# Packing the second layer's steps into fewer pairs, with three rotating PSUM banks in place of four, and a reordered tail

## The chip, the cores and the metric

The kernel runs on one core of a Trainium2 chip. The metric is the device time in microseconds of one execution, as a median over runs. The engines are PE (TensorE, matrix products), DVE (VectorE), ACT (ScalarE), POOL (GpSimd) and SP (which issues the DMAs). Each works through its own queue in order, and they meet through semaphores.

## The reference

Four batches of 512 tokens, each a vector of 128, go through two transformer layers with a layer normalisation after every residual sum:

```python
x = ln(x + attn0(x))    # rotary softmax attention, 16 heads of 8
x = ln(x + ffn0(x))     # 16 experts, grouped top-4 of 16, plus a shared expert
x = ln(x + attn1(x))    # linear attention: features elu(x R) + 1, 32 per head
x = ln(x + ffn1(x))     # x W + b, plus 8 low-rank experts, top-2
# attn1, per head, with q', k' the features of q and k:
kv = sum_s k'[s] v[s];  k_sum = sum_s k'[s]
out[s] = q'[s] kv / max(q'[s] k_sum, 1e-6)
```

## The kernel before

All data is fp32 (the softmax scores are split into bf16 parts). The softmax attention of all batches comes first, up to about 269 us. Then comes the **expert loop** of 36 pairs: for batch b, 8 pairs of experts and one shared pair (`PAIRS` is 9, the shared pair is the ninth). In pair i PE issues the gate product and the up product (line 833, 128x512 each), then the first step of the list `beside[i]`, then the down product of pair i-1 (line 820), then the other steps of the list. ACT takes tanh of the gate (line 986), DVE makes the hidden tile from gate, up and the routing weight (three operations, lines 1325 and 1027), and the down product of pair i needs that tile.

The lists `beside[i]` hold the **second layer** of an earlier batch, spread over the pairs by the table `steps`: (pair offset, step, part). One batch's chain is: `chunk` (residual sum of the experts' output and its statistics), `norm1` (POOL raises the variance to -1/2, DVE normalises in four rows, line 1071), `x2T` (PE transposes, ACT copies), `kp`, `qp`, `V` (projections), `K` and `Q` (features: four PSUM tiles each, on PE at lines 705 and 720), `KV` (730), `KT` (734), `O` in two halves (739), `AT` (682), `Y1` (685), `norm2`, `x3T` (689), `lg` and `la` (743, 746), `ghT` (749), `Y2` with the base product (754, 586), `norm3`, store. For a feature tile of batches 0 to 2 ACT reads the PSUM tile twice (exp, and +1, lines 929/930 for K, 942/943 for Q) into a buffer of two, and DVE combines them (1224, 1246). So ACT may start tile i only after DVE has taken tile i-2. After KT DVE builds `KVB`, the masked right-hand side of O.

A program decides the **PSUM banks**: each step takes a bank, and before writing it PE waits until the last user's tile has been read out (`wait_free`). Gate products are all in bank 0, up products alternate between 2 and 3. The second layer's steps take the banks 6, 7, 4, 1 in turn, in the order of the lists. Bank 7 also holds the steps of the kind `x2T`.

After the last down product comes the **tail**, an order written by hand, `layer2`: what is left of batches 1 and 2, and batch 3's whole second layer. Its banks come from `tail_bank`. There `one` adds 1 to the feature banks by a product, so that batch 3's features need one ACT read for two banks. `flush` lets DVE finish the statistics and normalisations it holds back in a list (`urgent`), `advance` takes some steps of them, and `root` and `scale` are the two halves of a normalisation: POOL's power, and the moment when DVE takes the rows into its list. `WARM` is a number of dummy bf16 products (line 761) ahead of a step.

The loop's DVE work that is not a step itself (statistics, normalisations, the routing `route`, the gates `lora_gates`) is drawn in pieces by `step(n)` behind the other operations.

## Time and profile before

| what | us |
|---|---|
| median of 3 runs (lowest, highest) | 479.54 (478.46, 482.11) |
| profiled execution, its time | 478.46 |
| its span, first to last instruction | 476.4 |
| outside the span | 2.06 |
| expert loop, first gate product to last down product | 269.5 to 424.1 |
| tail, up to the end of the span | 52.3 |
| granted TensorE clock, mean over the span | 0.982 |

The span is what the timeline covers; the time of an execution is 2.06 us more. A granted clock of 1.00 is the upper of TensorE's two levels (2.4 GHz), 0.50 the lower (1.2 GHz).

### The profile page before, as it was taken

What the parts mean: (1) busy time and instruction counts of PE and PEld (TensorE: products, weight loads), DVE (VectorE), ACT (ScalarE), POOL (GpSimd) and SP (SyncE); (2) the same over time, 40 slices, a digit from 0 to 9 for tenths busy, and PEclk for the clock granted to TensorE, in tenths of its full rate; (3) what the DMA queues carried; (4) which work ended last, traced back from release to release, by engine and by line L of the source; (5) the groups of instructions that cost most, each with busy time, mean ns of one, the idle gap of its engine ahead of it and who ended that gap; (6) DMA issues with size and microseconds to landing.
All of it is one profiled execution on the core that took longest, in us unless ns stands there. A gap on an engine that the chain in (4) does not pass through costs nothing. (4 is left out here: it accounts for less than half of the span.)

```text
span 476.4 us, 8304 instructions
## 1 busy us (share of the span) xinstructions
PE 440.1 (92%) x3049; PEld 223.3 (47%) x3085; DVE 374.5 (79%) x1000; ACT 233.6 (49%) x324; POOL 104.9 (22%) x103
## 2 busy tenths in 40 slices
PE   8789979999999999999799999998999999998783
PEld 3333323333432334333243456665766675675772
DVE  6299887889689888987986298869786897887466
ACT  2405646666676665675468612336335623634220
POOL 9891070800637000200002000210020022003012
PEclk9999989999999999999999999999999999999788
DMA  5765433122432024331003222321122112000001
GB/s 160 247 172 200 101 97 112 56 78 75 123 119 96 19 72 122 113 116 31 1 24 77 35 69 88 83 72 46 45 76 59 45 37 95 3 1 23 1 1 44
DMA packets 24867, 36.19 MB, mean 76 GB/s; under 512 B 2678, under 2 KB 16246, under 8 KB 24822
## 3 DMA queue, kind: packets, MB, share of 16 engines
q1 hardware_dynamic: 24828, 35.67, 25.8%
q8 instruction: 24, 0.39, 0.4%
q14 instruction: 15, 0.12, 0.1%
HBM read 23.94 MB, written 11.53 MB: 74 GB/s over the span
## 5 line engine op out<-in xcount | busy, mean ns | idle before, releaser
L1156 DVE TENSOR_REDUCE negmax<-psum 128x1 f32<-128x512 f32 x256 | 169.8, 688 | 36.5 <-PE psum L541 36.3
L854 ACT ACTIVATE probs<-psum 128x1024 f32<-128x1024 f32 x128 | 127.6, 1023 | 61.2 <-PE psum L557 55.2
L541 PE MATMUL psum<-KS,QS 125*128 125x512 bf16 x256 | 98.9, 387 | 8.3 <-DVE negmax L1156 4.7
L576 PE MATMUL psum<-probs,VA 128*32 128x256 f32 x1024 | 81.0, 392 | 0.4 <-ACT probs L854 0.4
L557 PE MATMUL psum<-QS,KS 128*128 128x512 bf16 x226 | 69.9, 382 | 2.4 <-ACT probs L854 0.4
L833 PE MATMUL psum<-xT,late 128*128 128x512 f32 x144 | 68.5, 598 | 1.4 <-DVE QS L1325 1.4
L541 PEld LDWEIGHTS psum<-KS,QS 125*128 125x128 bf16 x256 | 24.6, 96 | 82.7 <-DVE negmax L1156 38.5
L463 POOL TENSOR_SCALAR var<-mv 128x4 f32<-128x4 f32 x16 | 3.6, 227 | 246.2 <-DVE mv L1063 246.1
L986 ACT ACTIVATE QS<-psum 128x512 f32<-128x512 f32 x36 | 21.6, 599 | 50.6 <-PE psum L833 50.6
L820 PEld LDWEIGHTS psum<-late,QS 128*128 128x128 f32 x288 | 35.7, 191 | 14.2 <-issue 10.8
L1325 DVE SCALAR_TENSOR_TENSOR QS<-QS,psum 128x512 f32<-128x512 f32 x36 | 24.5, 679 | 20.9 <-ACT QS L986 20.9
L820 PE MATMUL psum<-late,QS 128*128 128x128 f32 x288 | 39.5, 280 | 0.2 <-DVE QS L1027 0.2
L576 PEld LDWEIGHTS psum<-probs,VA 128*32 128x32 f32 x1024 | 20.8, 108 | 38.7 <-issue 27.8
L833 PEld LDWEIGHTS psum<-xT,late 128*128 128x128 f32 x144 | 24.6, 191 | 19.5 <-issue 17.0
L557 PEld LDWEIGHTS psum<-QS,KS 128*128 128x128 bf16 x256 | 23.4, 99 | 20.5 <-issue 3.3
L441 POOL TENSOR_TENSOR rot<-rot,early 128x512 f32<-128x512 f32 x12 | 15.3, 1274 | 74.4 <-ACT rot L877 72.5
L761 PE MATMUL psum<-warm_in 128*128 128x512 bf16 x105 | 29.8, 401 | 1.6 <-POOL warm_in L495 1.5
L441 POOL TENSOR_TENSOR res<-res,late 128x512 f32<-128x512 f32 x12 | 14.4, 1197 | 42.0 <-ACT xT L896 42.0
L1027 DVE TENSOR_TENSOR QS<-QS,cw 128x512 f32<-128x512 f32 x32 | 22.9, 717 | 0.5
L1027 DVE TENSOR_TENSOR QS<-QS,psum 128x512 f32<-128x512 f32 x32 | 21.8, 682 | 1.3
L896 ACT ACTIVATE xT<-psum 128x512 f32<-128x512 f32 x12 | 7.2, 600 | 27.4 <-PE psum L689 27.4
L761 PEld LDWEIGHTS psum<-warm_in 128*128 128x128 bf16 x109 | 11.1, 102 | 14.3 <-issue 3.1
(146 smaller groups left out, 546.9 us busy)
## 6 DMA issues: line engine op xcount, KB each, us to landing
stack_dram<-parts SPq DMA_DIRECT2D x24, 384.0 KB, 3.6
cw<-w_dram SPq DMA_DIRECT2D x32, 256.0 KB, 3.2
KS<-stack_dram SPq DMA_DIRECT2D x16, 288.0 KB
QS<-stack_dram SPq DMA_DIRECT2D x16, 288.0 KB
late<-in_late SPq DMA_DIRECT2D x6, 330.5 KB, 4.6
res<-in_x SPq DMA_DIRECT2D x4, 256.0 KB, 3.6
w_dram<-wT SPq DMA_DIRECT2D x4, 256.0 KB, 4.3
out_y<-KS SPq DMA_DIRECT2D x4, 256.0 KB, 2.4
```

What stands on the lines that cost most here:

```text
L441: return nc.gpsimd.tensor_tensor(out=o, in0=a, in1=b, op=op)
L541: mm(sm_bank(u)[:, :], QS[b % 2][0:KROW, h, qt * P:(qt + 1) * P], KS[b % 2][0:KROW, h, :], start=True, stop=True).then_inc(sm_full, 1)
L557: last_ = mm(ps[2 * hf + j][:, :], KS[b % 2][0:KROW + 3, h, kt * P:(kt + 1) * P], QS[b % 2][0:KROW + 3, h, :], start=True, stop=True)
L576: last_ = mm(ps[6][32 * j:32 * j + 32, q], VA[b % 2][:, kt, h, :], probs[:, n % 2, j, q], start=(kt == 0 and half == 0), stop=(kt == NT - ...
L761: mm(bank[:, :], warm_in[:, 0:P], warm_in[:, :], start=True, stop=True)
L820: last_ = mm(bank_of(u)[:, t * D:(t + 1) * D], hid[:, i % 3, t * P:(t + 1) * P], w2, start=(p == 0 and t == 0), stop=(p == EP and t == NT ...
L833: mm(bank_of(u)[:, :], wt, xT[:, b * T:(b + 1) * T], start=True, stop=True).then_inc(fullness(u), 1)
L854: fn(probs[:, n % 2, 2 * hf:2 * hf + 2, :], psum[:, 2 * hf:2 * hf + 2, :], ACT.Exp, scale=float(DH) ** -0.5).then_inc(exp_done, 1)
L986: fn(gate_s[:, i % 2, :], bank_of(u)[:, :], ACT.Tanh, scale=0.5).then_inc(tanh_done, 1)
L1027: return V.tensor_tensor(out=o, in0=a, in1=b, op=op)
L1156: V.tensor_reduce(out=negmax[:, G % 4, i:i + 1], in_=sm_bank(u)[:, :], axis=X, op=ALU.max, negate=True).then_inc(sm_free, 1)
L1325: V.scalar_tensor_tensor(out=h_, in0=h_, scalar=1.0, in1=bank_of(g)[:, :], op0=ALU.add, op1=ALU.mult)\
```

## The change

The table `steps` is packed: K0 to K3 all in pair 5 of a batch's chain, Q0 to Q3 in pair 6, KV in 7, KT and both halves of O in 8 (before 9), AT, Y1 and norm2 a pair earlier, norm3 in 17 (before 18). So batch 2's O and batch 1's norm3 are now inside the loop. The gate products alternate between banks 0 and 1, the other steps rotate over 6, 7, 4; `la` has bank 7, and `lg` is always in bank 6 and sets the rotation on to 7. The tail is a new order with new banks. In it `root`/`scale` are gone, each normalisation is one step (`norm1`, `norm2`, `norm3`) and is put at the head of DVE's list for batch 3's tail. For batch 3, `qp` is biased by DVE in place of ACT. The dummy products are 6, 5, 5 in place of 2, 8, 8.

```diff
-WARM = {("x2T", 3): 2, ("x3T", 3): 8, ("ghT", 3): 8}
+WARM = {("x2T", 3): 6, ("x3T", 3): 5, ("ghT", 3): 5}
...
-            uses[0].append(("gate_e", i, 0))
+            uses[i % 2].append(("gate_e", i, 0))
...
+                elif kind == "la":
+                    bank = 7
...
-                    swap = (swap + 1) % 4
-                    bank = (6, 7, 4, 1)[swap]
+                    swap = (swap + 1) % 3
+                    bank = (6, 7, 4)[swap]
+                    if kind == "lg":
+                        bank, swap = 6, 1
...
-                if kind == "qp":
+                if kind == "qp" and a != last:
...
-                    urgent.append(normalise(int(kind[4:] or 0), a))
-                if kind == "scale":
-                    urgent.append(normalise(m, a))
+                    first = a == last and kind != "norm"
+                    urgent.insert(0 if first else len(urgent), normalise(int(kind[4:] or 0), a))
+                if kind == "qp" and a == last:
+                    wait_full(dve, u)
+                    wait_full(dve, ("Q", a - 1, 3))
+                    V.tensor_scalar(qT, bank_of(u)[:, :], c_["bq_col"], None, ALU.add).then_inc(qT_done, 1)
```

Three places show what moves. The first is PE in pairs 32 and 33 (705 is K of batch 2, 720 its Q, 743 and 746 are lg and la of batch 1, 820 a down product, 833 gate and up). Before:

```order
L705 MATMUL psum<-late,probs 128x256 x4
L820 MATMUL psum<-late,QS 128x128 x4
L833 MATMUL psum<-xT,late 128x512 x2
L720 MATMUL psum<-probs,late 128x512 x2
L820 MATMUL psum<-late,QS 128x128 x4
L730 MATMUL psum<-KS,VK 17x64 x32
L749 MATMUL psum<-early,KS 128x128 x4
L833 MATMUL psum<-xT,late 128x512 x2
```

And now, from K0 on:

```order
L705 MATMUL psum<-late,probs 128x256 x4
L820 MATMUL psum<-late,QS 128x128 x4
L705 MATMUL psum<-late,probs 128x256 x4
L743 MATMUL psum<-late,xT 128x8 x4
L746 MATMUL psum<-late,xT 128x128 x4
L833 MATMUL psum<-xT,late 128x512 x2
L720 MATMUL psum<-probs,late 128x512 x2
L820 MATMUL psum<-late,QS 128x128 x4
L720 MATMUL psum<-probs,late 128x512 x2
L833 MATMUL psum<-xT,late 128x512 x2
```

K2/K3 come one down product behind K0/K1, with lg directly behind them, and both halves of Q stand in pair 33.

The second place is PE at the end of the loop (833 is pair 35's gate and up, 734 is KT of batch 2, 739 its O, 586 and 754 are Y2 of batch 1, 594 is `one`). Before:

```order
L820 MATMUL psum<-late,QS 128x128 x4
L734 MATMUL psum<-early,kvt 128x128
L586 MATMUL psum<-late,xT 128x128 x4
L754 MATMUL psum<-late,KS 128x128 x4
L820 MATMUL psum<-late,QS 128x128 x4
L739 MATMUL psum<-KVB,QS 128x36 x16
L594 MATMUL psum<-share_b,ones_b 128x512 x4
L761 MATMUL psum<-warm_in 128x512 x2
L689 MATMUL psum<-early,res 128x128 x4
```

And now:

```order
L833 MATMUL psum<-xT,late 128x512 x2
L734 MATMUL psum<-early,kvt 128x128
L820 MATMUL psum<-late,QS 128x128 x4
L739 MATMUL psum<-KVB,QS 128x36 x16
L586 MATMUL psum<-late,xT 128x128 x4
L754 MATMUL psum<-late,KS 128x128 x4
L820 MATMUL psum<-late,QS 128x128 x4
L594 MATMUL psum<-share_b,ones_b 128x512 x4
L682 MATMUL psum<-early,attn 128x128 x4
L685 MATMUL psum<-late,attnT 128x128 x4
L761 MATMUL psum<-warm_in 128x512 x6
L689 MATMUL psum<-early,res 128x128 x4
```

O stands behind the down product of pair 34, inside the loop, and AT and Y1 of batch 2 come before the transpose x2T of batch 3 (689).

The third place is DVE behind the last expert product (z is a residual sum, 1071 on KS a norm3, 1071 on res a norm1 or norm2). Before:

```order
L1027 TENSOR_TENSOR KVB<-psum,late 128x4x4
L1027 TENSOR_TENSOR KVB<-psum,late 128x4x32
L1027 TENSOR_TENSOR z<-psum,res 128x512 x2
L1058 BN_STATS stats<-z 128x6 x4
L1063 BN_AGGR mv<-stats 128x2 x4
L1058 BN_STATS stats<-z 128x6 x4
L1063 BN_AGGR mv<-stats 128x2 x4
L1269 TENSOR_SCALAR rt<-psum 128x32
L1270 RECIPROCAL rt<-rt 128x32
L1027 TENSOR_TENSOR attn<-psum,rt 128x256
L1071 TENSOR_SCALAR res<-z,mv,rstd 128x128 x4
```

And now:

```order
L1027 TENSOR_TENSOR z<-psum,res 128x512
L1058 BN_STATS stats<-z 128x6 x4
L1063 BN_AGGR mv<-stats 128x2 x4
L1027 TENSOR_TENSOR z<-psum,res 128x512
L1071 TENSOR_SCALAR KS<-z,mv,rstd 128x128 x4
L1058 BN_STATS stats<-z 128x6 x4
L1063 BN_AGGR mv<-stats 128x2 x4
L1027 TENSOR_TENSOR z<-psum,res 128x512
L1058 BN_STATS stats<-z 128x6 x4
L1063 BN_AGGR mv<-stats 128x2 x4
L1071 TENSOR_SCALAR res<-z,mv,rstd 128x128 x4
```

Norm1 of batch 3 (1071 on res) stood behind two sums with their statistics; now it is behind three sums, three sets of statistics and norm3 of batch 1.

## Rows read from the trace of the kernel before

**Rows 1.** The page, first part: busy us, share of the span, instructions, by engine

```profile
PE 440.1 (92%) x3049; PEld 223.3 (47%) x3085; DVE 374.5 (79%) x1000; ACT 233.6 (49%) x324; POOL 104.9 (22%) x103
```

**Rows 2.** One stretch of the loop: busy us by engine (PE, PEld, DVE, ACT, POOL), PEclk

```profile
380.00:400.00 20.00, 20.00 (x115) 14.45 (x114) 18.26 (x59) 4.87 (x8) 4.86 (x7) 1.00 0.17 53
```

**Rows 3.** Timeline of PE, 402 to 410: start, us, line, [idle before]

```profile
402.48 1.88 PE L833 MATMUL psum<-xT,late 128*128 128x512 f32 x4
404.29 1.13 PE L705 MATMUL psum<-late,probs 64*128 64x256 f32 x8
405.35 1.16 PE L820 MATMUL psum<-late,QS 128*128 128x128 f32 x8
406.35 0.96 PE L743 MATMUL psum<-late,xT 128*128 128x8 f32 x8
...
408.13 1.88 PE L833 MATMUL psum<-xT,late 128*128 128x512 f32 x4
```

**Rows 4.** Timeline of ACT, the same stretch

```profile
405.45 0.60 ACT L929 ACTIVATE KS<-psum 128x512 f32<-128x512 f32 x1 [1.32 <-PE psum L705]
405.95 0.68 ACT L930 ACTIVATE probs<-psum,plus 128x512 f32<-128x512 f32 x1
406.52 0.60 ACT L929 ACTIVATE KS<-psum 128x512 f32<-128x512 f32 x1
407.00 0.70 ACT L930 ACTIVATE probs<-psum,plus 128x512 f32<-128x512 f32 x1
```

**Rows 5.** Timeline of DVE, pairs 14 and 33

```profile
325.33 0.68 DVE L1224 SCALAR_TENSOR_TENSOR KS<-KS,probs 128x512 f32<-128x512 f32 x1
...
410.01 0.69 DVE L1325 SCALAR_TENSOR_TENSOR QS<-QS,psum 128x512 f32<-128x512 f32 x1 [1.27 <-ACT QS L986]
...
413.47 0.66 DVE L1224 SCALAR_TENSOR_TENSOR KS<-KS,probs 128x512 f32<-128x512 f32 x1
...
415.48 0.68 DVE L1325 SCALAR_TENSOR_TENSOR QS<-QS,psum 128x512 f32<-128x512 f32 x1
```

**Rows 6.** Timeline of PE, two waits in the loop

```profile
327.31 1.98 PE L833 MATMUL psum<-xT,late 128*128 128x512 f32 x4 [1.42 <-DVE QS L1325]
...
401.99 0.66 PE L689 MATMUL psum<-early,res 128*128 128x128 f32 x4 [0.69 <-DVE res L1071]
```

**Rows 7.** Timeline of PE, end of the loop and x2T

```profile
424.13 3.66 PE L739 MATMUL psum<-KVB,QS 128*128 128x36 f32 x32
427.84 0.81 PE L594 MATMUL psum<-share_b,ones_b 128*128 128x512 bf16 x3
...
430.25 0.66 PE L689 MATMUL psum<-early,res 128*128 128x128 f32 x4 [1.17 <-DVE res L1071]
```

**Rows 8.** Timeline of DVE, the first statistics of the tail

```profile
424.94 0.86 DVE L1058 BATCH_NORM_STATS2 stats<-z 128x6 f32<-128x128 f32 x4
...
427.23 0.38 DVE L1063 BATCH_NORM_AGGREGATE mv<-stats 128x2 f32<-128x6 f32 x4
...
429.08 1.11 DVE L1071 TENSOR_SCALAR res<-z,mv,rstd 128x128 f32<-128x128 f32 x4 [0.55 <-POOL rstd L441]
```

**Rows 9.** Timeline of PE, batch 3's O, Y1 and x3T

```profile
443.86 5.42 PE L739 MATMUL psum<-KVB,QS 128*128 128x36 f32 x32 [1.18 <-DVE KVB L1027]
...
452.88 2.06 PE L685 MATMUL psum<-late,attnT 128*128 128x128 f32 x8
...
459.78 0.66 PE L689 MATMUL psum<-early,res 128*128 128x128 f32 x4 [0.81 <-DVE res L1071]
```

**Rows 10.** Stretches: busy us by engine, then PEclk, DMA share, GB/s; and a wait

```profile
63.50:66.50 3.00, 2.78 (x12) 0.64 (x12) 2.15 (x4) 1.26 (x2) 2.83 (x3) 0.50 0.30 62
424.00:444.00 20.00, 15.90 (x162) 10.70 (x162) 15.98 (x50) 6.98 (x9) 4.85 (x7) 1.00 0.05 14
445.50:455.50 10.00, 9.77 (x47) 9.37 (x47) 2.85 (x9) 1.42 (x3) 1.09 (x1) 0.51 0.00 0
...
63.21 0.22 PE L675 MATMUL psum<-identb,maxq 128*48 128x128 bf16 x1 [1.91 <-DVE maxq L1027]
```

More of the change, by code:

```diff
@@ L217, in program @@
             beside[at].append((kind, b, i))
-        steps = ((0, "chunk", 0), (1, "norm1", 0), (3, "x2T", 0), (4, "kp", 0), (4, "qp", 0), (5, "K", 0),
[3 rows of a table removed]
+        steps = ((0, "chunk", 0), (1, "norm1", 0), (3, "x2T", 0), (4, "kp", 0), (4, "qp", 0), (4, "V", 0), (5, "K", 0),
[3 rows of a table added]
         for n in reversed(range(NB)):
@@ L226, in program @@
         del beside[NB * PAIRS:]
-        layer2 = [("chunk", 3, 0), ("root", 3, 1), ("flush", 3, 0), ("O", 2, 0), ("scale", 3, 1), ("flush", 3, 1), ("O", 2, 1),
[4 rows of a table removed]
-                  ("base", 2, 0), ("advance", 2, 4), ("scale", 3, 2), ("x3T", 3, 0), ("ghT", 2, 0), ("lg", 3, 0), ("la", 3, 0),
-                  ("base", 3, 0), ("advance", 3, 40), ("Y2", 2, 0), ("flush", 2, 2), ("root", 2, 3), ("ghT", 3, 0),
-                  ("Y2", 3, 0), ("flush", 3, 3), ("root", 3, 3), ("scale", 2, 3), ("scale", 3, 3)]
-        tail_bank = {("O", 2): 6, ("x2T", 3): 4, ("AT", 2): 5, ("kp", 3): 6, ("Y1", 2): 7, ("qp", 3): 4, ("V", 3): 5,
-                     ("KV", 3): 4, ("KT", 3): 5, ("O", 3): 0, ("x3T", 2): 4, ("lg", 2): 5, ("la", 2): 6, ("AT", 3): 7,
-                     ("Y1", 3): 2, ("ghT", 2): 3, ("x3T", 3): 4, ("base", 2): 5, ("lg", 3): 6, ("la", 3): 7, ("base", 3): 0,
-                     ("ghT", 3): 1}
+        layer2 = [("chunk", 3, 0), ("flush", 3, 0), ("one", 3, 0), ("AT", 2, 0), ("Y1", 2, 0), ("norm1", 3, 0), ("x2T", 3, 0),
[5 rows of a table added]
+        tail_bank = {("AT", 2): 6, ("Y1", 2): 4, ("x2T", 3): 7, ("kp", 3): 6, ("qp", 3): 4, ("V", 3): 7,
+                     ("KV", 3): 2, ("x3T", 2): 3, ("KT", 3): 0, ("lg", 2): 1, ("la", 2): 2, ("O", 3): 4, ("ghT", 2): 3,
+                     ("AT", 3): 6, ("Y1", 3): 7, ("base", 2): 0, ("x3T", 3): 6, ("lg", 3): 4, ("la", 3): 5, ("base", 3): 1,
+                     ("ghT", 3): 3}
         crowded = {s for one in beside for s in one}
@@ L250, in program @@
             uses[5].append(("y_e", b, 0))
-        rotating = ("kp", "qp", "K", "Q", "V", "KV", "KT", "O", "AT", "Y1", "x3T", "lg", "la", "ghT", "Y2")
+        rotating = ("kp", "qp", "K", "Q", "V", "KV", "KT", "O", "AT", "Y1", "x3T", "lg", "ghT", "Y2")
         swap = 0
@@ L257, in program @@
                         for i in range(4):
-                            uses[(2, 3, 0, 1, 6, 7, 2, 3)[4 * c + i]].append(("KQ"[c], b, i))
+                            uses[(2, 3, 0, 1, 4, 5, 6, 7)[4 * c + i]].append(("KQ"[c], b, i))
                     elif kind == "base":
@@ L477, in beside_pool @@
                     deviation(0, a)
-                if kind == "root":
-                    deviation(m, a)
                 if kind == "norm1":
@@ L609, in beside_pe @@
                 if kind in ("norm", "norm1", "norm2", "norm3", "chunk", "load", "split", "store", "late", "res", "maxq", "dev", "flush",
-                            "advance", "root", "scale"):
+                            "advance"):
                     return
```

15 rows, old and new, of tables (layer2, steps) are left out of this document.

## The prediction

> **What bounds the kernel now.** I read the page's first part for the balance of the engines: TensorE (PE) is busy 92% of the span, VectorE (DVE) 79%, ScalarE (ACT) 49% [rows 1]. Then the stretches of the expert loop: in its later part PE has no idle time at all while DVE is at 18.26 of 20 us [rows 2]. So there every microsecond of PE work or of PE waiting lengthens the kernel, and DVE has only a tenth to spare. Third, the timeline of the three engines in one pair [rows 3 to 5], for how long a PSUM bank stays taken after PE has filled it. Fourth, the tail after the last expert product. There PE, ACT and DVE take turns along one chain (transpose, copy, product, features, sums, statistics, normalise), and what counts is which step stands in front of another on an in-order engine [rows 7, 8]. Last, the granted clock: it is 1.00 from 424 to 444 us, then PE runs at the lower level (0.50) for about ten microseconds [rows 10], and the 32 small products of O take 5.42 us in place of 3.66 [rows 7, 9].
>
> I call the pairs by number: pair 32 is the one whose gate and up products start at 402.48, pair 33 at 408.13 [rows 3, 5], and "batch n's second layer" runs in pairs 9(n+1) onward.
>
> **Part 1: three rotating banks, K and Q packed into one pair each.** Per batch the second layer now issues K0 to K3 in one pair and Q0 to Q3 in the next, while the banks they rotate over go from four to three. What a bank costs: K0/K1 start on PE at 404.29, and ACT's second read of K0 ends at 405.95 + 0.68 = 406.63, 2.34 us later; the four reads of one K pair occupy ACT from 405.45 to 407.70 [rows 3, 4].
> (a) K3 takes K0's bank (so in all three batches). K2/K3 can start at 406.68; PE, with the down product between, would be ready at 406.35: 0.33 us of stall. For Q it is the same bank distance and the same 0.33.
> (b) lg of the batch before is forced into bank 6, and now follows K3 at once. In batch 2's pair 32 bank 6 was last filled by K3. K2's first read starts 1.16 after its start as K0's did (404.29 to 405.45), so at 407.84, and four reads take 2.25: K3 is free at 410.09. PE is ready for lg at 406.68 + 1.06 = 407.74. Stall 2.4 us. In batch 1's pair 23 bank 6 holds K2 and bank 7 (la) holds K3: 1.3 for lg and 0.3 for la. In batch 0 there is no lg. Before, lg follows down directly with no idle [rows 3].
> (c) DVE after the packed Q. From the start of pair 33's own DVE work, 410.01, to the next pair's, 415.48, DVE is busy throughout with two K features in it [rows 5]. With four Q features it is 5.5 + 2 x 0.6 = 6.7 us, and ACT may read Q2 only after DVE has taken Q0 out of the two-deep buffer, which adds about 0.8: 7.5. Pair 34 adds 2.2. So the hidden tile of pair 34 is ready 1.7 + 7.5 + 2.2 = 11.4 us after pair 33's gate starts; PE arrives there after 11.5 (two pairs of 1.82, K or Q 2 x 1.06, KV 1.0, ghT 0.5, two downs of 1.0, the third gate/up 1.82, the 0.33 of (a)). Just hidden, no cost.
> (d) O is now in the shared pair, behind KT. Its mask product KVB stands on DVE behind that pair's two products: 11.4 + 1.8 = 13.15 against PE's 12.5. Stall 0.65 us. Before, O was a pair later and this wait was covered.
> (e) Batch 0 has no lg, but DVE is also working through the routing of batch 3: the K1 feature is only at 325.33 [rows 5]. Following the same rules through pairs 14 to 17 I get 0.33 + 0.35 (Q's bank) + 1.4 (Q3's bank, ACT having come late through the two-deep buffer) + 0.55 (the hidden tile) + 0.75 (KVB) = 3.4.
> Sum: batch 0 3.4; batch 1 0.33 + 1.6 + 0.33 + 0.65 = 2.9; batch 2 0.33 + 2.4 + 0.33 + 0.65 = 3.7. Together 10.0 us.
>
> **Part 2: what the loop gets back.** The gate product alternates between banks 0 and 1, so the 1.42 us wait at 327.31 for DVE's read of the only gate bank goes (1.6 with the pipelined end). Y1 and norm2 are a pair earlier, so x3T of batches 0 and 1 no longer waits for norm2, 0.69 each by the row, 0.86 from the previous product's pitch [rows 6]. Together 3.3 us. Moving O2 (3.7 us) from behind the loop into pair 35 changes nothing by itself: I count to the point where loop and O2 are both done, 427.84 before [rows 7]. Net of parts 1 and 2: +6.7 us, so that point is at 434.5. The two unknown sides: if ACT reads sooner than the pattern of rows 4 the net is 3; if the 2.4 us gap of (b) also drops the clock, it costs some 1.7 more. The row for that: after 1.91 us with nothing but one small product PE ran at 0.50 for about three microseconds [rows 10].
>
> **Part 3: from there to x2T of batch 3.** x2T needs norm1 of batch 3. Before, chunk 3's sum and statistics came with the first flush, GpSimd's power took from 427.61 to 429.08 (1.47) and x2T began at 430.25, 2.4 us after the common point [rows 7, 8]. Now DVE has in its queue, behind chunk 3's sum (1.0 to 1.7 us after the last down product, the common point): norm3 of batch 1, for whose power it waits until 2.6, four rows to 3.6; then chunk 3's statistics and aggregate, to 4.9; then the sum of Y1(2), its statistics and aggregate, to 6.8, which cover GpSimd's 1.47; then norm1's four rows, to 7.9. x2T at 7.9 in place of 2.4: +5.5 us. PE meanwhile has one, AT, Y1 and six warm products, to 4.8, and then nothing for 3.1 us.
>
> **Part 4: from x2T to the end.** Before 476.4 - 430.25 = 46.15. Counting the new order with every PE row at the upper clock: K at 4.1 after x2T, KV at 9.8 (K's second feature on DVE waits for three rows of norm2(2)), x3T(2) 10.8, lg 12.2, O 12.95 (before 13.6), AT 18.15, Y1(3) done 20.0, its sum, statistics, power and norm2(3) to 24.6, x3T(3) 24.6 (before 29.5: 459.78 - 430.25). Nearly all of the 4.9 is the clock: O to the end of Y1 takes 7.05 at the upper level, and took 454.94 - 443.86 = 11.1 [rows 9, 10]. From x3T(3) to the end 16.6 becomes 18.8, since norm3(2) now stands before batch 3's gates on DVE: 1.1 of waiting for the power, 1.1 for its rows. Sum 43.4, so -2.7.
> That supposes the clock never falls. The fall before cost 4 us of the chain. It followed a wait of 1.18 us before O [rows 9], and the other followed 1.91 us [rows 10]. The new tail has 3.1 us with nothing to do just ahead of x2T, K and Q, and a 2 us gap before x3T(3). I take one fall at 3 us, a little under what it cost before since part of it lies under DVE's longer queue.
>
> **Sum** against the profiled execution: 476.4 + 6.7 + 5.5 - 2.7 + 3 = 488.9 of span, and 2.06 around it (478.46 - 476.4): 491.0. The median of the three runs is 479.54, 1.1 above the profiled one, so this is 2.4% over it.
>
> **The rivals.** (A) *The bank waits don't bite.* ACT has half its time free [rows 1], and if PE's queue hides the reads, the loop only gets its 3.3 us back: 478.46 - 3.3 + 5.5 - 2.7 = 478.0, no change. Against it stands that ACT's second read of K0 ended 2.34 us after K0 started with ACT otherwise idle. The Trainium skill, "TensorE: Matmul & The Clock Gate", section on HAM oscillation, reports a kernel where "Adding PSUM double-buffering gave no further gain"; by that rule neither the lost fourth bank nor the gate's second one would matter, and the time would be rival A's less the 1.6 of the gate wait, 479.6. The row at 327.31 speaks against it: there one bank did cost 1.42 us. (B) *The clock never falls*: 476.4 + 2.06 + 6.7 + 5.5 - 2.7 = 488.0. For it: six and five warm products fill part of the gaps. (C) *The clock falls twice or more*, also in the loop after the 2.4 us gap: 491.0 + 1.7 + 4 = 496.7. (D) *Faster*: the packed loop lets batch 3's tail run denser, x2T waits only for chunk 3 and the clock stays up: the loop's 3.3 back and the tail -2.7, 478.5 - 6.0 = 472.5. It decides where norm3(1) is already normalised before chunk 3's sum; its power comes 1.5 us after an aggregate that is itself 1.1 us behind the last down product, so I see no room for it. (E) *The stalls bite by half* (the gaps overlap waits that were there anyway): 478.46 + 1.7 + 3.5 - 0.7 = 483.
>
> **How the numbers follow.** Forecast 0.44, B 0.20, C 0.14, A 0.07, E 0.11, D 0.04. No two runs of this kernel can be told apart by less than about 1%. Within 1% of 479.5 lie A and a part of E: 0.12. Faster 0.04. Slower 0.84. The range leaves out D, A and the far part of C: 482 to 497.
>
> **What would show it.** In the changed profile: PE idle of 2.4 us before lg of pair 32 and 1.3 before that of pair 23, released by ACT's reads; waits of some 0.3 before K2 and Q2 in each batch; about 0.65 before O, released by KVB; no wait of the gate product for DVE and none of x3T of batches 0 and 1; x2T of batch 3 7.9 us after the last down product, released by norm1; then a stretch at clock 0.50. I am wrong if lg starts straight behind K3, if DVE's backlog after the packed Q is over 2 us longer or shorter than in (c), or if the tail's clock behaves otherwise.

## The result and the profile after

| what | before | after |
|---|---|---|
| median of 4 runs, us | 480.06 (478.46 to 482.11) | 510.99 (508.72 to 512.26) |
| ratio, 95% interval | | 1.0636 [1.0576, 1.0697] |
| profiled execution; its span | 478.46; 476.4 | 510.35; 508.5 |
| first gate product | 269.48 | 271.44 |
| `one` (loop and O2 done) | 427.84 | 451.93 |
| loop, first gate to `one` | 158.4 | 180.5 |
| `one` to x2T of batch 3 | 2.4 | 7.9 |
| x2T to the end | 46.15 | 48.6 |
| granted clock, mean | 0.982 | 0.954 |

The kernel is 6.4% slower; the forecast was 2.4%, and the time is outside its range. Of 32.1 us more span, the loop has 22.1, x2T 5.5, the rest of the tail 2.5 and the start 2.0 (there the clock was low from 24.5 to 31.5 us, a place that no edit touches). Where two of a version's four executions were over 1.5% above its fastest (e9 below), its time and ratio go by the other two.

The page's first part, as [rows 1]:

```profile
PE 456.9 (90%) x3083; PEld 231.0 (45%) x3083; DVE 377.0 (74%) x1001; ACT 233.7 (46%) x323; POOL 104.6 (21%) x103
```

PE is busy 16.8 us longer with 34 rows more: the same products take longer, so it cannot be waits alone. The loop of both kernels, as stretches (length; then busy us of PE, PEld, DVE, ACT, POOL; PEclk, DMA share, GB/s), first of before:

```profile
269.50:427.80 158.30, 153.38 (x1005) 101.82 (x1005) 129.50 (x396) 62.90 (x114) 14.90 (x20) 1.00 0.20 56
```

and of after:

```profile
271.40:451.90 180.50, 164.67 (x1005) 109.19 (x1004) 130.75 (x384) 63.71 (x114) 14.70 (x19) 0.94 0.17 49
```

These two rows split the 22.1: PE is busy 11.3 us longer and idle 10.9 us longer (158.3 - 153.38 = 4.9, and 180.5 - 164.67 = 15.8). First the idle time, PE's timeline in the changed kernel (start, us, line, in brackets the idle time before it and who ended it), where [rows 3, 6] had nothing or other waits:

```profile
330.93 1.33 PE L720 MATMUL psum<-probs,late 32*128 32x512 f32 x4 [1.22 <-ACT probs L943]
...
361.86 1.16 PE L820 MATMUL psum<-late,QS 128*128 128x128 f32 x8 [1.33 <-DVE QS L1027]
...
371.80 1.03 PE L743 MATMUL psum<-late,xT 128*128 128x8 f32 x8 [1.32 <-ACT probs L930]
...
400.82 1.13 PE L820 MATMUL psum<-late,QS 128*128 128x128 f32 x8 [1.81 <-DVE z L1027]
...
412.97 1.16 PE L820 MATMUL psum<-late,QS 128*128 128x128 f32 x8 [1.36 <-DVE QS L1027]
...
423.97 1.84 PE L743 MATMUL psum<-late,xT 128*128 128x8 f32 x8 [2.39 <-ACT probs L930]
...
442.32 5.20 PE L739 MATMUL psum<-KVB,QS 128*128 128x36 f32 x32 [0.62 <-DVE KVB L1027]
```

The 1.22 is Q2 of batch 0; 1.32 and 2.39 are lg of pairs 23 and 32, each behind ACT's read of the K tile in its bank; 0.62 is O behind KVB. Three waits of down products (line 820), 1.33, 1.81 and 1.36, stand in no step of the prediction. They are explained on DVE and GpSimd, here ahead of the first (the two lists are of DVE and of GpSimd):

```profile
356.26 0.87 DVE L1058 BATCH_NORM_STATS2 stats<-z 128x6 f32<-128x128 f32 x4
357.16 0.38 DVE L1063 BATCH_NORM_AGGREGATE mv<-stats 128x2 f32<-128x6 f32 x4
357.46 0.65 DVE L1328 SCALAR_TENSOR_TENSOR QS<-QS,psum 128x512 f32<-128x512 f32 x1
358.99 1.11 DVE L1071 TENSOR_SCALAR res<-z,mv,rstd 128x128 f32<-128x128 f32 x1 [0.88 <-POOL rstd L443]
360.02 0.67 DVE L1027 TENSOR_TENSOR QS<-QS,psum 128x512 f32<-128x512 f32 x1
360.62 0.59 DVE L1071 TENSOR_SCALAR res<-z,mv,rstd 128x128 f32<-128x128 f32 x2
361.13 0.68 DVE L1027 TENSOR_TENSOR QS<-QS,cw 128x512 f32<-128x512 f32 x1
361.73 0.33 DVE L1071 TENSOR_SCALAR res<-z,mv,rstd 128x128 f32<-128x128 f32 x1
```

```profile
357.63 0.22 POOL L465 TENSOR_SCALAR var<-mv 128x4 f32<-128x4 f32 x1 [3.63 <-DVE mv L1063]
357.93 1.02 POOL L443 TENSOR_TENSOR rstd<-var,minus_half 128x4 f32<-128x4 f32 x1
358.93 1.08 POOL L443 TENSOR_TENSOR res<-res,late 128x512 f32<-128x512 f32 x1
```

DVE did all four statistics of norm2 at once, then stood 0.88 us until GpSimd's power was done. The two products that make the hidden tile (1027) were queued behind. The first normalising row then took 1.11 us while GpSimd ran its 128x512 addition (358.93, 1.08 us); its fellows take 0.33. Ahead of the 1.81, which is of norm3 of batch 0, DVE stood for GpSimd in the same way (0.90 us), without the long row.

The DVE work behind the packed Q, by contrast, is as forecast. Its two ends in pairs 33 and 34:

```profile
430.09 0.69 DVE L1328 SCALAR_TENSOR_TENSOR QS<-QS,psum 128x512 f32<-128x512 f32 x1 [3.83 <-ACT QS L986]
...
437.62 0.68 DVE L1328 SCALAR_TENSOR_TENSOR QS<-QS,psum 128x512 f32<-128x512 f32 x1
```

That is 7.5 us, and the down product that needs pair 34's hidden tile did not wait.

Now the busy time. The two longest stretches of low clock in the loop, with the one between them:

```profile
423.50:431.00 7.50, 7.03 (x22) 4.67 (x22) 1.98 (x9) 1.75 (x4) 0.00 (x0) 0.54 0.00 0
431.00:444.00 13.00, 12.12 (x124) 7.91 (x125) 9.60 (x30) 6.55 (x12) 0.00 (x0) 1.00 0.01 2
444.00:451.50 7.50, 7.50 (x40) 7.50 (x40) 2.31 (x7) 0.00 (x0) 0.00 (x0) 0.54 0.00 0
```

Adding up 1 - PEclk in slices of 0.5 us gives the lost clock: 1.71 us at 331.5 to 335.5, 1.71 at 372.5 to 376.5, 3.41 at 423.5 to 431.0, 3.42 at 444.0 to 451.5: 10.25 us in the loop, where before lost none. That is the 11.3 us of extra busy time but for 1.1. In the tail 5.12 us are lost (461 to 465 and 478.5 to 485.5), as much as before in one piece (445.5 to 456).

A profile is one execution. One minus the mean granted clock, times the span, gives the lost clock of any execution, over its whole span: 8.6 in the profiled execution of the kernel before and 8.6 to 15.4 us in 53 further ones, and 22.8 to 27.0 in the five of the changed kernel. So the difference is no accident of one profile, but the kernel before also loses up to 7 us more in some executions than in the profiled one.

The tail's PE rows, as [rows 7, 9], and two of DVE, as [rows 8]:

```profile
451.93 1.03 PE L594 MATMUL psum<-share_b,ones_b 128*128 128x512 bf16 x4
...
459.86 0.66 PE L689 MATMUL psum<-early,res 128*128 128x128 f32 x4 [3.33 <-DVE res L1071]
...
474.56 3.74 PE L739 MATMUL psum<-KVB,QS 128*128 128x36 f32 x32
...
488.65 0.66 PE L689 MATMUL psum<-early,res 128*128 128x128 f32 x4 [1.57 <-DVE res L1071]
...
497.78 0.65 PE L749 MATMUL psum<-early,KS 128*128 128x128 f32 x4 [3.76 <-DVE KS L1027]
499.12 2.08 PE L754 MATMUL psum<-late,KS 128*128 128x128 f32 x8 [0.69 <-ACT KS L956]
```

```profile
454.61 1.11 DVE L1071 TENSOR_SCALAR KS<-z,mv,rstd 128x128 f32<-128x128 f32 x4 [0.89 <-POOL rstd L443]
...
458.72 1.08 DVE L1071 TENSOR_SCALAR res<-z,mv,rstd 128x128 f32<-128x128 f32 x4
```

x2T starts 7.93 us after `one`. Norm3 of batch 1 stands on DVE for GpSimd's power (0.89), its four rows take 1.11, and norm1's rows on `res` only come at 458.72. The last two rows of PE are batch 3's ghT, which waits 3.76 us for DVE's gates, and its Y2, the last product, at the lower clock. In the kernel before the Y2 took 1.16:

```profile
467.89 1.16 PE L754 MATMUL psum<-late,KS 128*128 128x128 f32 x8 [0.69 <-ACT KS L956]
```

From x3T of batch 3 to the end are 19.9 us (508.5 - 488.65) where [rows 9] give 16.6, and from x2T to that x3T 28.8 us where they give 29.5.

### The profile page after: what moved, and what is told of

Its sections match the earlier page's. It is cut to its first block and busy times, and to the rows that moved or that the text cites. A ratio compares the mean times of both kernels' runs of the same rounds, so it can differ in the third digit from the quotient of the medians.

```text
span 508.5 us, 8336 instructions
## 1 busy us (share of the span) xinstructions
PE 456.9 (90%) x3083; PEld 231.0 (45%) x3083; DVE 377.0 (74%) x1001; ACT 233.7 (46%) x323; POOL 104.6 (21%) x103
## 5 line engine op out<-in xcount | busy, mean ns | idle before, releaser
L541 PE MATMUL psum<-KS,QS 125*128 125x512 bf16 x256 | 100.1, 391 | 7.8 <-DVE negmax L1156 3.4
L557 PE MATMUL psum<-QS,KS 128*128 128x512 bf16 x256 | 76.0, 380 | 0.3
L833 PE MATMUL psum<-xT,late 128*128 128x512 f32 x144 | 72.1, 625 | 0.0
L1328 DVE SCALAR_TENSOR_TENSOR QS<-QS,psum 128x512 f32<-128x512 f32 x36 | 24.5, 679 | 24.1 <-ACT QS L986 23.9
L576 PEld LDWEIGHTS psum<-probs,VA 128*32 128x32 f32 x1024 | 20.8, 108 | 38.1 <-issue 27.1
L833 PEld LDWEIGHTS psum<-xT,late 128*128 128x128 f32 x144 | 26.0, 201 | 21.6 <-issue 20.8
L761 PE MATMUL psum<-warm_in 128*128 128x512 bf16 x107 | 32.2, 421 | 1.5 <-POOL warm_in L495 1.5
L1027 DVE TENSOR_TENSOR z<-psum,res 128x512 f32<-128x512 f32 x16 | 10.9, 680 | 11.8 <-PE psum L754 8.5
L1071 DVE TENSOR_SCALAR res<-z,mv,rstd 128x128 f32<-128x128 f32 x48 | 15.9, 372 | 4.6 <-POOL rstd L443 4.4
```

Source lines behind the costliest of these rows:

```text
L541: mm(sm_bank(u)[:, :], QS[b % 2][0:KROW, h, qt * P:(qt + 1) * P], KS[b % 2][0:KROW, h, :], start=True, stop=True).then_inc(sm_full, 1)
L557: last_ = mm(ps[2 * hf + j][:, :], KS[b % 2][0:KROW + 3, h, kt * P:(kt + 1) * P], QS[b % 2][0:KROW + 3, h, :], start=True, stop=True)
L576: last_ = mm(ps[6][32 * j:32 * j + 32, q], VA[b % 2][:, kt, h, :], probs[:, n % 2, j, q], start=(kt == 0 and half == 0), stop=(kt == NT - ...
L761: mm(bank[:, :], warm_in[:, 0:P], warm_in[:, :], start=True, stop=True)
L833: mm(bank_of(u)[:, :], wt, xT[:, b * T:(b + 1) * T], start=True, stop=True).then_inc(fullness(u), 1)
L1027: return V.tensor_tensor(out=o, in0=a, in1=b, op=op)
```

## The experiments

Theory when they began: the waits are as forecast, and the rest is TensorE's clock, which falls behind them, and DVE's waits for GpSimd's power. The rivals: the double gate bank costs what the fourth rotating bank gave; the falls come by themselves. Ratios are to the kernel before on the same chip. Lost clock is that of the profiled execution, without the last ten microseconds, in which PE has little to do. The last three columns are of the profiled execution too, the times are medians.

| run | time, us | ratio [95%] | loop | `one` to x2T | x2T to end |
|---|---|---|---|---|---|
| after | 510.99 | 1.0636 [1.0576, 1.0697] | 180.5 | 7.9 | 48.6 |
| e1 gaps filled | 507.31 | 1.0611 [1.0550, 1.0672] | 176.3 | 7.4 | 52.4 |
| e2 lg, la rotate | 508.18 | 1.0618 [1.0562, 1.0674] | 173.5 | 7.7 | 51.3 |
| e3 loop only | 510.15 | 1.0674 [1.0634, 1.0714] | 180.6 | 7.3 | 49.9 |
| e4 tail only | 490.88 | 1.0257 [1.0230, 1.0284] | 158.2 | 8.3 | 52.4 |
| e5 norm2 later | 503.83 | 1.0488 [1.0442, 1.0535] | 174.3 | 7.8 | 49.2 |
| e6 four banks | 502.84 | 1.0467 [1.0424, 1.0510] | 173.4 | 7.5 | 51.4 |
| e7 norm3(1) late | 507.04 | 1.0572 [1.0511, 1.0633] | 180.7 | 6.2 | 47.0 |
| e8 before, gaps filled | 476.48 | 0.9932 [0.9904, 0.9960] | 158.4 | 2.4 | 45.5 |
| e9 e2 + e5 + e7 | 497.07 | 1.0369 [1.0321, 1.0417] | 176.1 | 6.7 | 50.9 |
| e10 before, banks | 481.28 | 1.0014 [0.9986, 1.0041] | 162.9 | 2.4 | 46.2 |
| e11 e8 + inside O | 476.02 | 0.9939 [0.9915, 0.9963] | 158.2 | 2.6 | 44.9 |
| e12 gap before x2T filled | 509.39 | 1.0626 [1.0598, 1.0654] | 179.6 | 8.1 | 49.6 |
| e13 inside O | 511.62 | 1.0665 [1.0623, 1.0707] | 184.0 | 8.1 | 48.9 |
| e14 e9 + inside O | 495.20 | 1.0320 [1.0277, 1.0363] | 170.9 | 6.4 | 47.9 |
| e15 e14, norm3(0) later | 497.49 | 1.0403 [1.0355, 1.0452] | 168.2 | 6.4 | 48.1 |

**e1: the waits stay, the gaps are filled with dummy products.**

```diff
+FILL = {("lg", 0, 0): 8, ("lg", 1, 0): 12, ("Q", 0, 2): 7}
...
+                if (kind, b, m) in FILL:
+                    keep_warm(FILL[kind, b, m], bank_of(("up_e", i + 1, 0)))
```

> The changed kernel with dummy bf16 products in three waits of the loop: 8 before lg of batch 0, 12 before lg of batch 1, 7 before Q2/Q3 of batch 0, written into the bank of the next pair's up product. No wait is shortened. Theory C (the clock): in the changed kernel PE ran at the lower level from 331.5, 372.5, 423.5 and 444.0 on, 10.2 us of lost clock in the loop, which is more than half of what the loop lost beyond the stalls. With the first three gaps filled these falls go (about 6.8 us of lost clock) and the time drops by 5 to 8 us, to some 504. Theory W (the waits alone): the loop is slower because ACT and DVE are behind, and PE at half rate lies in their shadow; then the clock rows rise but the time stays within 1.5 us of the changed kernel's 511.

The falls at 331, 372 and 423 are gone, with the same products waited for; the loop is 4.2 us shorter. The stretch that was at 0.54 now reads 1.00, but the one behind O of batch 2 came as before, and a new one of 1.70 us behind O of batch 1 (388 to 392):

```profile
423.50:431.00 7.50, 7.24 (x46) 3.09 (x48) 5.69 (x26) 4.78 (x9) 0.00 (x0) 1.00 0.01 3
439.00:446.50 7.50, 7.50 (x38) 7.39 (x38) 3.21 (x10) 0.00 (x0) 0.00 (x0) 0.54 0.01 2
```

In the tail 10.25 us were lost in place of 5.12, and the median is no different from that of the changed kernel within the intervals, where theory C had some 504. In this profile the three falls went with the filled waits, but that did not keep the clock up elsewhere. How far a fall hangs on its wait is taken up again at e12.

**e2 and e6: banks.** e2 takes the fixed banks of lg and la away; e6 adds to that the fourth bank and leaves one gate bank, as before.

```diff
-                elif kind == "la":
-                    bank = 7
...
-                    if kind == "lg":
-                        bank, swap = 6, 1
# e6 also:
-            uses[i % 2].append(("gate_e", i, 0))
+            uses[0].append(("gate_e", i, 0))
-                    swap = (swap + 1) % 3
-                    bank = (6, 7, 4)[swap]
+                    swap = (swap + 1) % 4
+                    bank = (6, 7, 4, 1)[swap]
```

> The changed kernel, with lg and la left in the rotation over banks 6, 7, 4 in place of the fixed banks 6 and 7. Only these two banks differ. lg then follows the tile of K1 (read out when PE is ready) and la that of K2. Theory C: the waits of 1.32 and 2.39 us before lg shrink to about 0.5 before la, and with them go two falls of the clock (1.7 and 3.4 us lost): the time drops by 2.7 + 3 to 5 us, to 503 to 505. Theory W: only the waits go, 2.7 us, to 508. A third possibility, that DVE's backlog takes the place of the waits: no change.

> The changed kernel with the banks of the kernel before in the loop: one gate bank, four rotating banks, lg and la in the rotation. K and Q stay packed. Theory C: the waits before K2, Q2, lg and la, 6.6 us over the three batches, go, and the falls of the clock at 331, 372 and 423 with them (6.8 us lost clock, about 5 of time); the gate's waits come back (1.5 to 3). The loop is 8 to 11 us shorter than the 180.5 of the changed kernel, where the rotation alone gave 7. Rival (DVE's backlog is the limit of the packed pairs): the loop stays at 173 to 175 as with the rotation alone, since one gate bank costs what the fourth bank gives.

e2: the waits of lg, 1.32 and 2.39, gave way to 0.33 (la's) in both batches, and the loop is 7.0 us shorter: 2.7 in PE's idle time, 4.4 in its busy time (5.1 of clock lost in place of 10.25). As a time, 508.2 can't be told from the changed kernel's, since the intervals overlap. e6: its loop is 173.4 against 173.5. The bank waits of K and Q went but for one of 0.28, and waits of the gate product for DVE came in their place:

```profile
334.33 1.98 PE L829 MATMUL psum<-xT,late 128*128 128x512 f32 x4 [1.67 <-DVE QS L1324]
...
379.92 1.98 PE L829 MATMUL psum<-xT,late 128*128 128x512 f32 x4 [1.55 <-DVE QS L1324]
```

A third, of 1.43, is in batch 2. So in the profiled executions the second gate bank and the fourth rotating bank are worth the same, as that rival had it. The times are less even: the intervals don't overlap, and e6 is 1.4% below e2, whose profile is the shortest of its four runs (505.4; the others 506.5 to 510.8). What the new banks cost beyond the forced bank of lg is thus between nothing, by the profiles, and 5 us by the medians or 7 by the ratios.

**e5: norm2 a pair later.** This is the missed wait by itself.

```diff
-(11, "norm2", 0)
+(12, "norm2", 0)
```

> The changed kernel with norm2 of batches 0 to 2 back at pair 12 of the chain (Y1 stays at 10). In the changed kernel PE waited 1.33 and 1.36 us for the hidden tile before the down product of pair 21 and of pair 30, right behind a pair in which DVE did all statistics at once, waited 0.9 us for GpSimd's power and had one normalise row take 1.11 us. Theory P (that is norm2's place): with a pair more between Y1 and norm2 the statistics spread out, the two waits go, 2.7 us of the loop, and x3T's wait comes back in part (0.3 to 0.7 twice): the loop is 1.3 to 2.7 us shorter, the time 508 to 510. Rival: DVE is full there whatever the order, and the waits stay: no change.

The waits of 1.33 and 1.36 us are gone (no wait of a down product over 0.4 but the one of 1.81), lg's 1.32 and 2.38 are as they were, and the loop is 6.2 us shorter, 2.7 by waits and 3.4 by clock. The time is 1.4% below that of the changed kernel, and the intervals don't overlap. The 0.69 us wait of x3T did not come back with it. So that gain came from Y1 being a pair earlier, and the earlier norm2 had gained nothing.

**e3 and e4: one half of the change each.** e3 has the changed loop (its `steps` and banks) with the tail order of before; e4 the loop of before with the changed tail (O2 and norm3 of batch 1 at its head).

```diff
# e4 against before: steps and banks of the loop kept, layer2 and its banks changed
+        layer2 = [("O", 2, 0), ("O", 2, 1), ("norm3", 1, 0), ("chunk", 3, 0), ...
+WARM = {("x2T", 3): 6, ("x3T", 3): 5, ("ghT", 3): 5}
```

> The changed loop (table of steps, banks) with the tail of the kernel before (order, banks, dummies, half-steps of the norms, qp on ACT), without O of batch 2 and norm3 of batch 1, which the loop has done. By the sum of the two traces the loop costs 22 us and the tail 8 (5.5 up to x2T, 2.5 behind it). So 511 - 8 = 503. If the tail's loss is only what the late loop hands over to it, the time stays at 511; if the old tail profits from a loop that has O done already, 500.

> The loop of the kernel before with the changed tail; O of batch 2 and norm3 of batch 1 stand at the head of the tail, since that loop does not hold them. If the parts add up, 480 + 8 = 488, with x2T of batch 3 some 5.5 us later than before behind the common point. If the tail's loss came from the loop, 480 to 482.

The tail alone costs 2.6%: x2T 8.3 us behind `one` in place of 2.4, and the way to the end 6.2 us longer, 10.2 lost in two stretches. The longer one (columns as above):

```profile
453.50:467.50 14.00, 13.31 (x62) 12.30 (x62) 6.42 (x35) 1.92 (x4) 0.98 (x2) 0.51 0.00 1
```

The changed loop under the old tail costs all of the 6.7%: norm3 of batch 1, now queued in the loop, stands ahead of chunk 3's statistics there too, and x2T comes 7.3 us behind `one`. The two halves are not additive.

Behind x2T the two tail orders can be compared at the same lost clock. Before and after lost 5.12 us each and took 46.15 and 48.6; e3 and e4 lost 10.25 and 10.24 and took 49.9 and 52.4. Both pairs have the new order 2.5 us longer.

**e7: norm3 of batch 1 out of the way of norm1**, put into the tail between V and norm2.

```diff
-                beside[PAIRS * (n + 1) + at].append((kind, n, c))
+                if (kind, n) != ("norm3", 1):
+                    beside[PAIRS * (n + 1) + at].append((kind, n, c))
...
-("V", 3, 0), ("norm2", 2, 0)
+("V", 3, 0), ("norm3", 1, 0), ("norm2", 2, 0)
```

> The changed kernel with norm3 of batch 1 taken out of the last pair of the loop and put into the tail behind V of batch 3. Before, DVE waits 0.89 us for its power and does its four rows ahead of chunk 3's statistics. If that is why x2T of batch 3 is late, x2T comes 1.9 us sooner, 6.0 in place of 7.9 us behind the start of the tail, and PE's gap is 1.4 in place of 3.3. The time falls by 2, and by up to 3.5 if the fall of the clock at 461 goes with the gap. If x2T is late for the statistics of Y1(2) alone, no change.

x2T starts 6.2 us behind `one` in place of 7.9, and the tail after it lost 3.42 us and took 47.0. The loop's waits and falls are those of the changed kernel. The time, 507.0, was to fall by 2 to 3.5 us; its interval overlaps that of the changed kernel, so as a time the gain is not shown.

**e12: nineteen dummies before x2T** in place of six, to fill the 3.3 us in which PE has nothing to do.

```diff
-WARM = {("x2T", 3): 6,
+WARM = {("x2T", 3): 19,
```

> The changed kernel with 19 dummy products ahead of x2T of batch 3 in place of 6, some 4.2 us, in the wait of 3.3 us. x2T itself waits for DVE and comes at the same time (0 to 0.3 us later). If the gap brings the fall of the clock at 461, the projections take 1.9 in place of 3.6 us, K starts 2 us sooner, and from x2T to the end are 46 to 47 us in place of 48.6: time 508.5 to 509. If a later fall takes its place, no change or up to 1.7 us more.

The fall at 461 went, and one twice as long stood later. The first stretch is where the changed kernel had its first tail fall:

```profile
461.00:465.00 4.00, 4.00 (x29) 2.63 (x27) 1.91 (x3) 1.79 (x3) 0.75 (x1) 1.00 0.00 0
472.00:486.00 14.00, 13.31 (x61) 12.18 (x61) 6.42 (x35) 1.79 (x3) 1.26 (x2) 0.51 0.00 1
```

The time is the same. A fall taken away in one place came in another, as in e1.

This edit leaves the loop alone, and yet its falls lie elsewhere: at 342, 373, 390 and 427.5, 8.5 us in all. The wait of 1.22 us was there, and no fall came behind it; the gate and up products ran at full rate:

```profile
329.85 1.13 PE L720 MATMUL psum<-probs,late 32*128 32x512 f32 x4 [1.22 <-ACT probs L943]
330.91 1.98 PE L833 MATMUL psum<-xT,late 128*128 128x512 f32 x4
```

The changed kernel, e3, e7, e12 and e13 all keep the loop's waits. In all five profiles a fall followed the waits of 1.32 and 2.39, in four of them that of 1.22. A fall behind O of batch 2 came in four as well. So a fall's place changes from one execution to the next, and one profile does not show that a single fall was removed by an edit.

**e10: only the banks, on the kernel before** (two gate banks, three for the steps).

```diff
-            uses[0].append(("gate_e", i, 0))
+            uses[i % 2].append(("gate_e", i, 0))
-                    swap = (swap + 1) % 4
-                    bank = (6, 7, 4, 1)[swap]
+                    swap = (swap + 1) % 3
+                    bank = (6, 7, 4)[swap]
```

> The kernel BEFORE (its steps, its tail) with the changed banks in the loop: gate products alternating between 0 and 1, and three rotating banks, lg and la in the rotation. If the packing made the third bank too few, three are enough here: the wait of 1.42 us of the gate product goes, nothing comes in its place, and the time is 1.4 us below the kernel before, 478.5. If three banks are too few in any order, new waits before K2/K3 or Q2/Q3 appear and the time is 2 to 6 us above.

No change in time, though PE waited a little less: the gate's 1.42 us gave way to 0.37 of a down product, and in all the loop's idle time was 4.6 us against 4.9. There is no wait for a bank of K or Q, so three banks are enough for the old order of steps, and it is the packing that made them too few. But the clock fell behind O of batches 0 and 1, where it had not in the profile of the kernel before:

```profile
339.50:346.50 7.00, 7.00 (x24) 4.93 (x24) 4.43 (x15) 0.60 (x1) 1.26 (x2) 0.51 0.12 37
387.00:391.00 4.00, 4.00 (x11) 1.97 (x11) 3.34 (x16) 0.60 (x1) 1.70 (x3) 0.57 0.12 46
```

Whether the banks brought these two falls is open: over the whole span e10's twelve executions lost 9.5 to 16.3 us of clock, those of the kernel before on the same chip 8.6 to 14.4.

The Trainium skill, "TensorE: Matmul & The Clock Gate", section on HAM oscillation, has a kernel where "Adding PSUM double-buffering gave no further gain". In e10 the second gate bank, with one bank less for the steps, gave none either (ratio 1.0014); no run here has it alone.

**e8 and e11: the clock in the kernel before.** e8 fills its two gaps in the tail with dummies, before KT and O of batch 3; e11 sets six more inside that O, between its small products.

```diff
-WARM = {("x2T", 3): 2, ("x3T", 3): 8, ("ghT", 3): 8}
+WARM = {("x2T", 3): 2, ("x3T", 3): 8, ("ghT", 3): 8, ("KT", 3): 4, ("O", 3): 4}
# e11 also, within O:
+                            if b == last and c % 2 and (t, c) != (1, NG - 1):
+                                keep_warm(1, ps[3])
```

> The kernel BEFORE with four dummy bf16 products each ahead of KT and ahead of the first O of batch 3, in its two waits of 1.18 us, after which its clock had fallen at 445.5 for ten microseconds (5.1 us of lost clock). If the gaps bring the fall, it goes, O takes 3.7 in place of 5.4 us and the time drops by 3 to 4 us, to 475.5. If the small products before the gaps bring it, or the fall comes later in its place, the time stays within 1 us.

> The kernel BEFORE with the four dummy products ahead of KT and of O of batch 3, and a dummy between every two of O's sixteen small products of batch 3 (7 in all). In the run without the latter the clock fell at 444.5 all the same, in the middle of O, though the gaps were filled. If the small products are what it falls after, it stays up now: O takes 5.2 us with its dummies, AT, lg, Y1 and la run at full rate, 5.1 us of lost clock go, and the time drops by 2 to 3 us below that run, to 474. If it falls again, the dummies cost 1.5 us: 478.

In e8 O no longer waited 1.18 us but 0.31, and the fall behind it came all the same, at its full length. In e11 that stretch stayed at 1.00, and a short one came later. First e8, then e11:

```profile
445.50:455.50 10.00, 9.77 (x48) 9.37 (x49) 3.89 (x23) 2.02 (x4) 1.54 (x3) 0.52 0.00 1
```

```profile
445.50:455.50 10.00, 8.46 (x66) 6.93 (x64) 6.29 (x37) 2.02 (x4) 2.35 (x3) 1.00 0.00 1
458.50:462.00 3.50, 3.50 (x19) 3.50 (x18) 2.90 (x22) 0.83 (x2) 0.00 (x0) 0.51 0.00 0
```

So in the kernel before the clock fell behind O's small products also when the wait ahead of them, which the prediction had named, was mostly filled, and it stayed up when they were interleaved with dummies. The other executions bear this out: over the whole span e8's ten lost 4.7 to 11.5 us, e11's seven 3.3 to 6.2. Both versions are 0.6 to 0.7% faster than the kernel before, and so faster than both kernels; between them no difference can be measured.

**e9: e2, e5 and e7 together.**

> The changed kernel with three edits at once: lg and la in the rotation, norm2 back at pair 12, norm3 of batch 1 in the tail behind V. K and Q stay packed, and the tail is the changed one. If the losses are separate, the loop is 7.0 + 6.2 us shorter than the changed one's 180.5, some 167, x2T comes 6.2 after the tail's start, and the rest is 47 to 51: span 490 to 495, time 492 to 497. If DVE's backlog behind the packed pairs takes the place of what is removed, the loop stays at 172 or more and the time above 500.

The four times lie between 495.4 and 506.2. The profile is of the highest of them, with 12 us of clock lost in its loop, so it does not tell what the waits cost. The next three runs tell more.

**e13 to e15: dummies inside O in the changed kernel, then with the waits taken out.**

```diff
# e13 and e14: within O, three in each half
+                            if b and c % 2 and (t, c) != (1, NG - 1):
+                                keep_warm(1, ps[3] if b == last else bank_of(("up_e", PAIRS * (b + 1) + 7, 0)))
# e15 also
-(17, "norm3", 0)
+(18, "norm3", 0)
```

> The changed kernel with three dummy products set between the 16 small products of each half of O, for batches 1, 2 and 3 (in the loop for 1 and 2, in the tail for 3). The waits stay as they are; six dummies cost each O about 1.3 us if nothing hides them. The theory that O's many small products are what the clock falls behind expects the falls behind O of batches 1 and 2 gone (in the changed kernel 444.0 to 451.5 lost 3.4 us), so the loop 180.5 + 2.6 - 3.4 = about 179.7 or less, and the fall behind batch 3's O gone, the time 505 to 509. The rival, that the falls come from the waits of 1.2 to 2.4 us ahead, expects them to stay and the loop to be 2.6 us longer, the time 512 to 514. A third, that falls only move, expects the same lost clock in other places: 511 to 513.

> The changed kernel with lg and la back in the rotation, norm2 a pair later, norm3 of batch 1 in the tail, and the dummy products inside O of batches 1 to 3. The version without the dummies lost 12 us of clock in its loop in the profiled execution, and its four times lay between 495 and 506. If the dummies hold the clock, the loop has only its small waits and half of O's dummies left: 158.4 + 2 + 2.6 to 3 of waits = 163 to 165, x2T 6.7 behind it, the time 488 to 492. If the falls only move, the loop stays over 170 and the time at 498 to 504.

> The version of the run before (lg and la rotated, norm2 a pair later, norm3 of batch 1 in the tail, dummies inside O) with norm3 of batch 0 in pair 27 and not 26, as in the kernel before. In that version the first down product of batch 3 waited 1.81 us at 398.44 for the sum z, which stood on VectorE behind norm3's wait for GpSimd's power. The theory that it is this order expects the wait gone or under 0.4 and the loop 1.5 to 1.8 us shorter: 169.2, the time 493.5. The rival, that the sum comes late for another reason (the four statistics ahead of it), expects 1.8 to stay and 495. If the clock falls elsewhere it may hide in 3.4 us.

e13: all falls of the changed kernel are there, at 329.5, 374, 425 and 445.5, and one more at 343; lost in the loop 11.97. Dummies in O took none of them away while the waits stood. e14: with the waits of lg and of norm2's hidden tiles gone as well, one fall is left in the loop (3.41 us, behind the O of batch 0, which has no dummies), and the four times lie close together (494.9 to 496.9):

```profile
340.50:347.50 7.00, 7.00 (x23) 4.93 (x23) 3.08 (x8) 0.60 (x1) 0.00 (x0) 0.51 0.01 2
423.50:431.00 7.50, 7.24 (x93) 4.26 (x92) 6.57 (x23) 5.54 (x11) 0.00 (x0) 1.00 0.01 3
...
398.44 1.13 PE L819 MATMUL psum<-late,QS 128*128 128x128 f32 x8 [1.81 <-DVE z L1026]
```

The stretch at 423.5 had 0.54 in the changed kernel. The loop is 9.6 us shorter than there, with 12 dummies more in it (2.6 us). The first down product of batch 3 still waited 1.81 us for the sum z. In e15, where norm3 of batch 0 is no longer ahead of that sum on DVE, this is:

```profile
393.48 1.13 PE L819 MATMUL psum<-late,QS 128*128 128x128 f32 x8 [0.56 <-DVE z L1026]
...
400.93 0.66 PE L686 MATMUL psum<-early,res 128*128 128x128 f32 x4 [0.80 <-DVE res L1070]
```

1.81 became 0.56, x2T of batch 2 got 0.5 of it back as its own wait, the loop is 168.2 us and lost 1.71. That settles the third missed wait by its own undoing; net of x2T's it was worth 0.8 us. In time there is no gain: the median is 2.3 us above that of e14, and the four times lie between 492.9 and 498.9. The profile is of the lowest, with 10.8 us of clock lost over the whole span; the other three lost 14.8 to 18.4, so the loop of 168.2 is that of the best execution.

## Why the prediction was wrong

**Right, by size:** (a), 0.33 forecast, 0.26 measured before K2 and Q2. (b), 2.4 and 1.3 forecast, 2.39 and 1.32 measured; the 0.3 of la did not come. (c), 7.5 us of DVE work behind the packed Q and no wait of the down product, as measured. (d), 0.65 forecast, 0.62. (e) forecast 3.4 for batch 0; its waits were 0.26, 0.22, 1.22 and 0.62, together 2.3. The 0.55 for the hidden tile is missing from it, as PE arrived late there at the lower clock; in e12, without that fall, it was 0.38. Part 2: the gate's 1.42 and x3T's 0.69 twice are gone. Taken together the steps' own waits come to 8.3 us against 10.0, and with what was given back (2.8) and two new small waits of x2T (0.5) the loop's net is 6.0 us against 6.7. Part 3: x2T 7.9 us behind `one`, as forecast, with DVE's queue in the forecast order, and e7 gave 6.2 when norm3(1) was taken out of it. That is what the kernel before has from its last down product to x2T (430.25 - 424.13 = 6.1 [rows 7]). So 3.7 of the 5.5 us is O2, which used to run in that time and is now inside the loop, and only 1.8 the longer queue. Rival A is out: PE did wait for those banks. Rival E is out too.

The forecast of 491.0 is 19.3 us below the profiled execution. Three steps of the prediction make some 17 of it.

**The moved normalisations were entered as a gain.** Part 2 took the earlier norm2 as pure gain, 0.86 us twice with Y1, and part 1's sum has no term for norm2 or norm3. The runs showed that with both a pair earlier DVE has one operation to put between their statistics and GpSimd's power, waits 0.9 us for it, for norm2 runs one row three times as long beside GpSimd's addition, and has the hidden tile or the sum z queued behind. Norm2 cost two waits of 1.33 and 1.36, norm3 one of 1.81: 4.5 us of PE. e5 took the first two away, e15 brought the third down to 0.56.

**The clock term failed, and it was the largest miss.** The prediction priced a fall in the loop at 1.7 us, held it in the range and left it out of the sum. There were four, 10.25 us. With 6.0 of net waits and 4.5 of missed ones that gives 20.8 of the 22.1. Rival C had this mechanism but at 1.7 + 4 us, two falls. The row it went by, 0.50 for three microseconds after 1.91 us of idle time [rows 10], priced the two short falls rightly, but the one behind the 2.4 us wait was 3.41, and one gap was counted as one fall. Three of the falls followed waits of 1.22, 1.32 and 2.39 us, the fourth followed O, after a wait of only 0.62. And waits of 1.33, 1.81 and 1.36 were followed by none, so the length of a gap did not decide by itself.

**Part 4 credited the new tail with 2.7 us that it does not have.** It set a chain without a fall, 43.4 us, against the 46.15 of a tail with one, and said itself that nearly all of the difference was the clock. At the same lost clock the new order is 2.5 us longer in both pairs of runs. It brings x3T of batch 3 0.7 us sooner (28.8 for 29.5) and then takes 3.2 longer: norm3(2) ahead of batch 3's gates, forecast at 2.2 us, and a last Y2 at the lower clock, 2.08 for 1.16. The fall put at 3 us was two, 5.12. That 43.4 + 5.1 = 48.5 meets the measured 48.6 so closely is in part luck: to x3T the sum has 24.6 + 5.1 = 29.7 against 28.8, and from there 18.8 against 19.9. The same sum is 0.2 us off in e7 (46.8 against 47.0), 1.2 in e4 (53.6, 52.4) and 0.6 in e12 (50.2, 49.6).

The start of the kernel adds 2.0 us that belong to no step of the prediction.

**What the runs leave open.** What decides where a fall comes. Taking one away brought another in e1 and e12, the changed tail loses between 3.4 and 10.2 us in its versions, and the falls move where nothing was edited (e12's loop). That the changed loop loses most of its falls when both its waits and O's small products are covered is seen in the profiles of e14 (3.41 us) and e15 (1.71), one each, and e15's is of its best execution. Even that loop, with 1.71 lost, is 9.8 us longer than before: 4.7 by PE's idle time and 5.2 by its busy time (158.6 against 153.4), of which the fall has 1.7, the dummies some 2.6, and 0.9 is not assigned. No run packs K and Q alone, with every other step where it was, nor has the second gate bank by itself.

## What to carry to other kernels

On an engine with no idle time a new wait can cost more than its length, where the clock is gated: products behind it may run at the lower level. Here the changed loop has 10.9 us more of idle time and 11.3 us more of busy time for the same products. The two need not go together, since e10's loop had no more idle time than the kernel before and still lost 5.1 us in its profile. So give the clock a term of its own in the sum, and compare two orders at the same lost clock. Before moving a normalisation earlier, count what is left on the in-order engine between its statistics and the moment another engine returns the power; that, not the rows' own time, is its price. When banks are dealt out again, look at the step that is forced out of turn (lg), not only at their number.
